# Arctan, Ln and Exp of some columns as a VectorE polynomial, and column sums by ScalarE's accumulator, in an arccos-attention kernel

## The chip, the cores and the metric

The kernel runs on one core of one Trainium2 chip. The metric is the device time of one launch in microseconds, the median of the runs shown. The engines are TensorE (PE in the rows, PEld for its weight loads), VectorE (DVE), ScalarE (ACT), GpSimd (POOL) and SyncE (SP, which issues most DMAs).

## What is computed

The reference is one transformer layer: a layer norm, an attention whose score is a power of the angle between normalized query and key, a second layer norm and a mixture of experts. The attention is what matters here:

```python
qkv = x @ w_qkv.T + b_qkv                       # x: 2 x 2048 x 256, after the layer norm
q, k = _l2norm(to_heads(q)), _l2norm(to_heads(k))   # 16 heads of 16
cos = einsum('bhsd,bhtd->bhst', q, k)
g_dist = arccos(clip(cos, -1 + 1e-7, 1 - 1e-7))
attn_score = (1.0 + g_dist) ** (-3.2)
n_r = sum(attn_score, axis=-1);  n_c = sum(attn_score, axis=-2)
k_tilde = attn_score / n_r[..., :, None] / n_c[..., None, :]
out = einsum('bhst,bhtd->bhsd', k_tilde / sum(k_tilde, axis=-1), v)
```

With 2 batches and 16 heads there are 32 score matrices of 2048 x 2048, each element of which passes through arccos and a power.

## The kernel before

The program has three blocks one after the other: the first half of the projections (about 110 us), the attention with all else laid beside it (to about 4820 us), and the last tokens' mixture of experts. The change lies in the attention.

A head's keys are split in two halves, so there are 64 **blocks** n of 1024 keys by 2048 queries. Keys are on the 128 partitions: a block is 8 tiles of 128 x 2048, that is 16384 columns in one half of the buffer `X`, which holds two blocks. The code writes n as 4 k + m, with m from 0 to 3; k runs over loops. `emit(k, m, beside)` of each engine is one step of the pipeline; `beside` names what is laid beside it: "weights" (k = 0 at m = 3, and k = 1 to 4: 17 blocks that also transpose expert weights and project second-batch tokens), "" (nothing; 15 blocks with the first three) and "tail" (k = 8 to 15: 32 blocks that also run the first batch's mixture of experts).

One block goes through these steps, each of which overwrites the tile in `X`:

- `clip` (L1198, VectorE, from PSUM): the cosine, made by TensorE (L1017) in pieces of 1024 columns through two PSUM buffers, is clipped. 16 pieces.
- `square` (L1480, GpSimd): one multiplication of a whole tile by itself, both inputs in SBUF. 8 tiles; each waits for its tile's two clips.
- `logs` (L1527, ScalarE): Ln(1 - c^2), in the pieces of `LOG_PIECES`, tiles 0 to 3 and 4 to 7; each waits for its squares.
- `halves` (L1538, ScalarE): a Sigmoid that turns this into a reciprocal root, in four pieces of two tiles. It waits for all logs, and needs another function table.
- `mult` (L1212, VectorE): the cosine, made by TensorE again, times that. 16 pieces; the first pair of tiles waits for the first Sigmoid piece.
- `angles` (L1546, ScalarE): Arctan, in three pieces (tiles 0 to 3, 4 and 5, 6 and 7); each waits for its last `mult`.
- `scores` (ScalarE): a table load, then Ln of 1 + arccos over all 16384 columns (L1554) and Exp with the factor -3.2 (L1574, two pieces of 8192).
- `values` (VectorE, for each half of the tiles): `reduce_sum` of the scores along the queries (L1222), a reciprocal (L1226), the values times it into `vp` (L1235, a multiplication with both inputs in SBUF).
- `add` (L1043, TensorE): `vp` times the scores into the head's output.

In some blocks (`summed`: tail, m = 0 and 3, second half) Exp takes the sums itself, tile by tile, in its accumulator (L1570), and VectorE makes no reduction.

Each engine's order is written out by hand. Step n issues, on VectorE: `values(n)`, 16 `mult` of block n + 1, the copy of the head's output when m is odd (L1434), what lies beside, 16 `clip` of block n + 2. On ScalarE: `scores(n)`, then `logs`, `halves` and `angles` of n + 1. On GpSimd: the 8 squares of n + 2. On TensorE: the first `mult` tile of n + 1, the adds of n, the other `mult` tiles, the cosines to be clipped of n + 2. So from one step to the next there is a ring: `mult` of n + 1, `clip` of n + 2, the last square, the last Ln piece, table load, first Sigmoid piece, `mult` of n + 2.

## Time and profile before

| | us |
|---|---|
| median of 3 runs | 5139.83 (5137.31 to 5144.29) |
| the profiled execution's own time | 5140.75 |
| its span, first to last instruction | 5139.0 |
| busy in it: ScalarE | 4788.6 (93%) |
| busy: VectorE | 4018.2 (78%) |
| busy: TensorE | 3060.0 (60%) |
| busy: GpSimd | 1943.9 (38%) |

Busy time says how much an engine did, not what set the end: for that a table is followed by the order of events in one step. In the timelines below, neighbouring instructions of the same form are merged: the first number is the start of the first in microseconds from the span's start, the second the length from there to the end of the last, xN their count, and the bracket the idle time of the engine ahead of it with what ended it.

### The profile page before, as it was taken

The page shows a single profiled execution, that of the slowest core. Times are in us where ns is not written, and L with a number is a line of the kernel's source. Part 1 is how long each engine was busy: PE and PEld are TensorE (multiplying, and loading weights), DVE is VectorE, ACT ScalarE, POOL GpSimd, SP SyncE. Part 2 cuts the span into 40 slices and gives each one's busy share as a digit, 9 for nine tenths or more (in the row PEclk, how much of TensorE's full clock was granted, in tenths as well). Part 3 has the DMA queues.
Part 4 walks back from the last instruction along what each step waited for, and adds up shares of the span by engine and source line. Part 5 has one row for each costly group of instructions (what it writes and reads, how often), then busy time and mean ns, then how long its engine had stood idle before and what let it go on. Part 6 is the DMA issues. An engine that isn't in the chain of part 4 may idle for free.

```text
span 5139.0 us, 37936 instructions
## 1 busy us (share of the span) xinstructions
PE 3060.0 (60%) x10488; PEld 820.4 (16%) x10622; DVE 4018.2 (78%) x4298; ACT 4788.6 (93%) x1261; POOL 1943.9 (38%) x678
## 2 busy tenths in 40 slices
PE   5445555555555544564457655665666566565799
PEld 3001111111111000010011111111111111111344
DVE  5778888888888877787688777877877787778577
ACT  4999999999999999999999999999999999999521
POOL 3344435543454334433443344334433443344000
PEclk8766777777777677657767678786867867686799
DMA  3000010000000000000011101010100101010200
GB/s 93 6 6 22 20 29 27 29 20 26 23 29 22 29 9 11 10 10 2 12 30 33 31 25 37 18 41 7 53 11 27 35 27 37 8 48 2 83 33 13
DMA packets 98897, 132.57 MB, mean 26 GB/s; under 512 B 37095, under 2 KB 74614, under 8 KB 98743
## 3 DMA queue, kind: packets, MB, share of 16 engines
q1 hardware_dynamic: 97167, 127.55, 8.0%
q0 software_dynamic: 576, 2.10, 0.1%
q10 hardware_dynamic: 1000, 1.31, 0.1%
q14 instruction: 112, 0.92, 0.1%
q8 instruction: 42, 0.69, 0.1%
HBM read 98.82 MB, written 31.98 MB: 25 GB/s over the span
## 4 chain that ended last, share of the span: by engine, by line
ACT 59%; issue 19%; DVE 11%; PE 8%; DMA 0%; DVEq 0%; ACTq 0%; SPq 0%
ACT X L1554 15%; ACT X L1527 12%; ACT X L1538 11%; ACT X L1546 10%; ACT X L1574 6%; PE psum L1794 3%; DVE X L1212 3%; DVE ncol L1222 3%; ACT X L1570 2%; DVE X L1198 2%; ACT L1538 1%; PE psum L1043 1%; PE psum L1017 1%; PE psum L1126 1%; PE psum L1058 1%
## 5 line engine op out<-in xcount | busy, mean ns | idle before, releaser
L1480 POOL TENSOR_TENSOR X<-X 128x2048 f32<-128x2048 f32 x504 | 1798.1, 3601 | 2082.7 <-DVE X L1198 2082.7
L1017 PE MATMUL psum<-stacks 128*128 128x512 bf16 x3962 | 1616.9, 500 | 990.1 <-DVE X L1212 464.0
L1212 DVE TENSOR_TENSOR X<-psum,X 128x1024 f32<-128x1024 f32 x1024 | 1189.0, 1220 | 467.3 <-ACT X L1538 444.0
L1198 DVE TENSOR_SCALAR X<-psum 128x1024 f32<-128x1024 f32 x1024 | 1196.9, 1219 | 133.8 <-PE psum L1017 102.8
L1043 PE MATMUL psum<-X,vp 128*32 128x512 f32 x4096 | 674.6, 822 | 978.7 <-DVE vp L1235 978.7
L1222 DVE TENSOR_REDUCE ncol<-X 128x4 f32<-128x8192 f32 x111 | 963.7, 8682 | 229.8 <-ACT X L1574 207.3
L1546 ACT ACTIVATE X<-X 128x4096 f32<-128x4096 f32 (+1 forms) x192 | 898.0, 4740 | 9.6 <-DVE X L1212 9.5
L1538 ACT ACTIVATE X<-X 128x4096 f32<-128x4096 f32 x256 | 904.8, 3605 | 0.7
L1554 ACT ACTIVATE X<-X,consts 128x16384 f32<-128x16384 f32 x64 | 892.9, 13951 | 0.8
L1527 ACT ACTIVATE X<-X,consts 128x8192 f32<-128x8192 f32 x126 | 889.7, 7108 | 0.0
L1574 ACT ACTIVATE X<-X 128x8192 f32<-128x8192 f32 x111 | 775.1, 7024 | 2.0
L1017 PEld LDWEIGHTS psum<-stacks 128*128 128x128 bf16 x4096 | 259.9, 104 | 2369.5 <-DVE X L1212 1209.7
L1043 PEld LDWEIGHTS psum<-X,vp 128*32 128x32 f32 x4096 | 155.4, 145 | 1473.7 <-DVE vp L1235 746.4
L1058 PE MATMUL psum<-V,u_t 128*128 128x512 f32 (+1 forms) x576 | 269.6, 599 | 4.4 <-DVE rows L1324 4.4
L1487 POOL CAST V<-V 128x512 bf16<-128x512 f32 x16 | 9.8, 610 | 638.8 <-DVE V L1373 638.8
L1794 PE MATMUL psum<-X 128*128 128x512 f32 (+1 forms) x576 | 248.3, 582 | 0.5 <-DVE X L1977 0.5
L1977 DVE SCALAR_TENSOR_TENSOR X<-psum,X 128x256 f32<-128x256 f32 x240 | 104.2, 479 | 62.1 <-PE psum L1794 58.1
L1324 DVE SCALAR_TENSOR_TENSOR rows<-psum,gate,rows 128x256 f32<-128x256 f32 x256 | 123.0, 481 | 24.9 <-PE psum L1058 20.2
L1058 PEld LDWEIGHTS psum<-V,u_t 128*128 128x128 f32 x576 | 113.6, 200 | 104.2 <-issue 77.1
L1794 PEld LDWEIGHTS psum<-X 128*128 128x128 f32 x576 | 109.3, 194 | 114.4 <-issue 100.7
L1570 ACT ACTIVATE X<-X 128x2048 f32<-128x2048 f32 x60 | 113.5, 1893 | 0.0
L1850 ACT ACTIVATE X<-psum 108x128 bf16<-108x128 bf16 x16 | 4.4, 277 | 92.7 <-PE psum L1784 92.7
(207 smaller groups left out, 1470.2 us busy)
## 6 DMA issues: line engine op xcount, KB each, us to landing
V<-expert_w SPq DMA_DIRECT2D x64, 512.0 KB, 3.6
stacks<-qk_parts SPq DMA_DIRECT2D x256, 64.0 KB
stacks<-qk_parts SPq DMA_DIRECT2D x62, 192.0 KB
head_out<-evac SPq DMA_DIRECT2D x32, 256.0 KB, 2.0
qk_parts<-V SPq DMA_DIRECT2D x192, 32.0 KB, 1.5
qk_parts<-X SPq DMA_DIRECT2D x42, 128.0 KB, 2.0
expert_w<-u_t SPq DMA_DIRECT2D x17, 256.0 KB, 2.6
rows<-in_L_ffn_Wr_dram SPq DMA_DIRECT2D x16, 256.0 KB, 2.8
```

What stands on the lines that cost most here:

```text
L1017: return nc.tensor.matmul(dst, stacks[:, 1, buf, keys:keys + P], stacks[:, 0, buf, q0:q0 + n], start=True, stop=True)
L1043: mm = nc.tensor.matmul(ps_sum[32 * j:32 * j + 32, :], vp[:, i, :], X[:, m % 2, i, j * 512:(j + 1) * 512], start=(m % 2 == 0 and i == 0), ...
L1198: nc.vector.tensor_scalar(X[:, m % 2, i, j * CW:(j + 1) * CW], ps_cos[j % 2], -CLIP, CLIP, ALU.max, ALU.min).then_inc(cos_ok, 1)
L1212: nc.vector.tensor_tensor(part, ps_cos[j % 2], part, ALU.mult).then_inc(cos_ok, 1)
L1222: nc.vector.reduce_sum(ncol[:, a:b], X[:, m % 2, a:b, :], AX.X).then_inc(sums_ok, 1)
L1480: nc.gpsimd.tensor_tensor(own, own, own, ALU.mult).then_inc(square_ok, 1)
L1527: nc.scalar.activation(own, own, ACT.Ln, bias=one_c, scale=-1.0).then_inc(log_ok, 1)
L1538: nc.scalar.activation(own, own, ACT.Sigmoid, scale=-0.5).then_inc(half_ok, 1)
L1546: nc.scalar.activation(own, own, ACT.Arctan).then_inc(atan_ok, 1)
L1554: nc.scalar.activation(own, own, ACT.Ln, bias=theta_c, scale=-2.0).then_inc(log2_ok, 1)
L1574: nc.scalar.activation(own, own, ACT.Exp, scale=POWER).then_inc(score_ok, 1)
L1794: mm = nc.tensor.matmul(dst, u_t[j % 2][:, kc, :], we_t[c][:, kc, :], start=(kc == 0), stop=(kc == KC - 1 and wide == 2 * D))
```

## The change

VectorE takes the first 1280 of the 2048 columns of tile 4 (`OWN`) of a block out of ScalarE's hands (768 in the tail blocks with m = 0 or 3, apart from block 32). For these columns it evaluates (1 + arccos)^-1.6 as a polynomial of degree 14 in the product that `mult` leaves, by Horner's rule, and squares it: 15 steps (`power`), the first and the one before the last with one tensor input, the other 13 with two, in `series` and `X`, both in SBUF. The last also sums what it writes. Every step waits for the one ahead of it by the semaphore `series_ok`. ScalarE's Arctan, Ln and Exp leave these columns out; all Exps are now of one tile with accumulated sums, so that `reduce_sum` is gone everywhere. Blocks 0 and 63 are left whole. The steps for block n + 1 are laid into step n: one after each of `mult` tiles 5, 6 and 7, and two after each of `clip` tiles 0 to 5. `LOG_PIECES` becomes tiles 0 to 4 and 5 to 7.

```diff
--- before.py
+++ after.py
@@ -38,6 +38,12 @@
     LN_EPS = 1e-5
     TINY = 1e-12
 
+    WIDE, NARROW, OWN = 1280, 768, 4
+    HALF_POWER = (0.22074544, 0.2747732, 0.27789333, 0.16783102, 0.04685655,
+                  -0.00211988, 0.0055489684, 0.011366735, 0.00030105538, -0.0049138735,
+                  0.000107382955, 0.00195573, 1.1141572e-05, -0.00035675603)
+    POWER_STEPS = len(HALF_POWER) + 1
+
     x_rows = x.rearrange("b s d -> (b s) d")
     out_rows = out.rearrange("b s d -> (b s) d")
 
@@ -85,6 +91,8 @@
         gate2 = sb("gate2", [P, 2, NX], fp32)
         gate2_t = sb("gate2_t", [NX, 2, P], fp32)
         small2 = sb("small2", [P, 256], fp32)
+        series = sb("series", [P, WIDE], fp32)
+        part = sb("part", [P, 1], fp32)
         ident = sb("ident", [P, P], fp32)
         identb = sb("identb", [P, P], bf16)
         consts = sb("consts", [P, 4], fp32)
@@ -624,6 +632,7 @@
         sums_ok = sem("sums_ok")
         atan_ok = sem("atan_ok")
         log2_ok = sem("log2_ok")
+        series_ok = sem("series_ok")
         score_ok = sem("score_ok")
         nc_ok = sem("nc_ok")
         vp_ok = sem("vp_ok")
@@ -710,15 +719,12 @@
         side_step = sem("side_step")
         t_in = sem("t_in")
 
-        LOG_PIECES = ((0, 4), (4, 8))
+        LOG_PIECES = ((0, 5), (5, 8))
         HALF_PIECES = ((0, 2), (2, 4), (4, 6), (6, 8))
         ATAN_PIECES = ((0, 4), (4, 6), (6, 8))
         EXP_PIECES = ((0, 4), (4, 8))
         LAST_PIECES = ((0, 4), (4, 7), (7, 8))
-
-        def summed(m, beside, piece):
-
-            return beside == "tail" and m in (0, 3) and piece == 1
+        assert OWN == EXP_PIECES[1][0]
 
         at[0] = (KC * NC * 2 - KC) * D
 
@@ -839,6 +845,17 @@
 
             return not (isinstance(k, int) and (expert(k, m) >= TOKENS or (k == 0 and m < 3)))
 
+        def powered(k, m):
+
+            return not (isinstance(k, int) and 4 * k + m in (0, NB - 1))
+
+        def width(k, m, beside):
+
+            if not powered(k, m):
+                return 0
+            late = beside == "tail" and not starts(k, m)
+            return NARROW if late and m % 4 in (0, 3) else WIDE
+
         def old_token(k, m):
 
             return not (isinstance(k, int) and k == 0)
@@ -1211,16 +1228,33 @@
                         part = X[:, m % 2, i, j * CW:(j + 1) * CW]
                         nc.vector.tensor_tensor(part, ps_cos[j % 2], part, ALU.mult).then_inc(cos_ok, 1)
 
+                def power(k, m, beside, s):
+
+                    n = 4 * k + m
+                    own = X[:, m % 2, OWN, 0:width(k, m, beside)]
+                    acc = series[:, 0:width(k, m, beside)]
+                    if s == 0:
+                        dve.wait_ge(cos_ok, mults(n, OWN))
+                        nc.vector.tensor_scalar(acc, own, HALF_POWER[-1], None, ALU.mult).then_inc(series_ok, 1)
+                        return
+                    dve.wait_ge(series_ok, (n - 1) * POWER_STEPS + s)
+                    if s < POWER_STEPS - 2:
+                        nc.vector.scalar_tensor_tensor(acc, acc, HALF_POWER[-1 - s], own, ALU.add, ALU.mult
+                                                       ).then_inc(series_ok, 1)
+                    elif s == POWER_STEPS - 2:
+                        nc.vector.tensor_scalar(acc, acc, HALF_POWER[0], None, ALU.add).then_inc(series_ok, 1)
+                    else:
+                        nc.vector.scalar_tensor_tensor(own, acc, 1.0, acc, ALU.mult, ALU.mult,
+                                                       accum_out=part[:, :]).then_inc(series_ok, 1)
+
                 def values(k, m, piece, beside):
 
                     n = 4 * k + m
                     a, b = (LAST_PIECES if ends(k, m) else EXP_PIECES)[piece]
                     dve.wait_ge(score_ok, n * len(EXP_PIECES) + piece + 1)
-                    if not ends(k, m) and summed(m, beside, piece):
-                        dve.sem_inc(sums_ok, 1)
-                    elif not ends(k, m):
-                        nc.vector.reduce_sum(ncol[:, a:b], X[:, m % 2, a:b, :], AX.X).then_inc(sums_ok, 1)
-                        dve.wait_ge(sums_ok, n * len(EXP_PIECES) + piece + 1)
+                    if a == OWN and powered(k, m):
+                        nc.vector.tensor_tensor(ncol[:, a:a + 1], ncol[:, a:a + 1], part[:, :], ALU.add).then_inc(sums_ok, 1)
+                        dve.wait_ge(sums_ok, n)
 
                     wait(dve, sum_ps, (n - 1) * BT + b)
                     nc.vector.reciprocal(vp[:, a:b, HD:HD + 1].rearrange("p t o -> p (t o)"), ncol[:, a:b]).then_inc(nc_ok, 1)
@@ -1423,9 +1457,12 @@
                         todo = []
                     for piece in range(len(LAST_PIECES if ends(k, m) else EXP_PIECES)):
                         values(k, m, piece, beside)
+                    chained = has(k, m + 1) and powered(k, m + 1)
                     if has(k, m + 1):
                         for i in range(BT):
                             mult(k, m + 1, i)
+                            if chained and i > OWN:
+                                power(k, m + 1, beside, i - OWN - 1)
                     if m % 2 == 1:
                         head = 2 * k + m // 2
                         dve.wait_ge(sum_ps, (head + 1) * KT)
@@ -1444,6 +1481,9 @@
                     for i in range(BT):
                         if has(k, m + 2):
                             clip(k, m + 2, i)
+                        if chained:
+                            for s in range(BT - OWN - 1 + 2 * i, min(BT - OWN + 1 + 2 * i, POWER_STEPS)):
+                                power(k, m + 1, beside, s)
                         if beside == "weights" and i == 4:
                             token_rows(k, m)
                         if beside == "weights" and i == 7:
@@ -1518,6 +1558,10 @@
                 def tiles(m, a, b):
                     return X[:, m % 2, a:b, :]
 
+                def rest_of(m, a, b, skipped):
+
+                    return tiles(m, a, b).rearrange("p t s -> p (t s)")[:, skipped if a == OWN else 0:]
+
                 def logs(k, m):
 
                     n = 4 * k + m
@@ -1537,12 +1581,12 @@
                         own = tiles(m, a, b)
                         nc.scalar.activation(own, own, ACT.Sigmoid, scale=-0.5).then_inc(half_ok, 1)
 
-                def angles(k, m):
+                def angles(k, m, beside):
 
                     n = 4 * k + m
                     for a, b in ATAN_PIECES:
                         act.wait_ge(cos_ok, mults(n, b - 1))
-                        own = tiles(m, a, b)
+                        own = rest_of(m, a, b, width(k, m, beside))
                         nc.scalar.activation(own, own, ACT.Arctan).then_inc(atan_ok, 1)
 
                 def scores(k, m, beside):
@@ -1550,28 +1594,19 @@
                     n = 4 * k + m
                     nc.scalar.preload_act_table_set("natural_log_exp_and_others")
                     act.wait_ge(atan_ok, (n + 1) * len(ATAN_PIECES))
-                    own = tiles(m, 0, BT)
-                    nc.scalar.activation(own, own, ACT.Ln, bias=theta_c, scale=-2.0).then_inc(log2_ok, 1)
+                    skipped = width(k, m, beside)
+                    for a, b in ((0, OWN), (OWN, BT)) if skipped else ((0, BT),):
+                        own = rest_of(m, a, b, skipped)
+                        ins = nc.scalar.activation(own, own, ACT.Ln, bias=theta_c, scale=-2.0)
+                    ins.then_inc(log2_ok, 1)
                     act.wait_ge(log2_ok, n + 1)
-                    if ends(k, m):
-
-                        act.wait_ge(vp_ok, n * len(EXP_PIECES))
-                        for a, b in LAST_PIECES:
-                            for i in range(a, b):
-                                own = X[:, m % 2, i, :]
-                                ins = nc.scalar.activation(own, own, ACT.Exp, scale=POWER, accum_out=ncol[:, i:i + 1])
-                            ins.then_inc(score_ok, 1)
-                        return
-                    for piece, (a, b) in enumerate(EXP_PIECES):
-                        if summed(m, beside, piece):
-                            act.wait_ge(vp_ok, n * len(EXP_PIECES))
-                            for i in range(a, b):
-                                own = X[:, m % 2, i, :]
-                                ins = nc.scalar.activation(own, own, ACT.Exp, scale=POWER, accum_out=ncol[:, i:i + 1])
-                            ins.then_inc(score_ok, 1)
-                            continue
-                        own = tiles(m, a, b)
-                        nc.scalar.activation(own, own, ACT.Exp, scale=POWER).then_inc(score_ok, 1)
+
+                    wait(act, vp_ok, n * len(EXP_PIECES))
+                    for a, b in LAST_PIECES if ends(k, m) else EXP_PIECES:
+                        for i in range(a, b):
+                            own = X[:, m % 2, i, skipped if i == OWN else 0:]
+                            ins = nc.scalar.activation(own, own, ACT.Exp, scale=POWER, accum_out=ncol[:, i:i + 1])
+                        ins.then_inc(score_ok, 1)
 
                 def emit(k, m, beside):
                     scores(k, m, beside)
@@ -1587,7 +1622,7 @@
                     if has(k, m + 1):
                         logs(k, m + 1)
                         halves(k, m + 1)
-                        angles(k, m + 1)
+                        angles(k, m + 1, beside)
 
                 def first_square(i):
                     act.wait_ge(cos_ok, clips(0, i))
@@ -1621,7 +1656,7 @@
                 first_logs(6)
                 first_logs(7)
                 halves(0, 0)
-                angles(0, 0)
+                angles(0, 0, "")
                 periods(act, emit)
 
 
```

On VectorE, a step without work beside it (step 1 of the attention) is this before. L1212 is `mult`, L1198 `clip`, L1222 the reduction; the last three rows come again for the second half.

```order
L1212 TENSOR_TENSOR X<-psum,X 128x1024 x16
L1198 TENSOR_SCALAR X<-psum 128x1024 x16
L1222 TENSOR_REDUCE ncol<-X 128x4
L1226 RECIPROCAL vp<-ncol 128x4
L1235 TENSOR_TENSOR vp<-V,vp 128x4x16
```

The same stretch after begins so (L1229 is `mult`, L1215 `clip`, L1238 the polynomial's first step, L1242 the next twelve).

```order
L1229 TENSOR_TENSOR X<-psum,X 128x1024 x12
L1238 TENSOR_SCALAR series<-X 128x1280
L1229 TENSOR_TENSOR X<-psum,X 128x1024 x2
L1242 SCALAR_TENSOR_TENSOR series<-series,X 128x1280
L1229 TENSOR_TENSOR X<-psum,X 128x1024 x2
L1242 SCALAR_TENSOR_TENSOR series<-series,X 128x1280
L1215 TENSOR_SCALAR X<-psum 128x1024 x2
L1242 SCALAR_TENSOR_TENSOR series<-series,X 128x1280 x2
```

The last two rows come five times, and the stretch ends as follows.

```order
L1215 TENSOR_SCALAR X<-psum 128x1024 x2
L1245 TENSOR_SCALAR series<-series 128x1280
L1247 SCALAR_TENSOR_TENSOR X,part<-series 128x1280
L1215 TENSOR_SCALAR X<-psum 128x1024 x4
L1260 RECIPROCAL vp<-ncol 128x4
L1269 TENSOR_TENSOR vp<-V,vp 128x4x16
L1256 TENSOR_TENSOR ncol<-ncol,part 128x1
```

So two reductions left the end of the step, and fifteen polynomial steps came between its `mult` and `clip` pieces, twelve of them between clips.

On ScalarE, one step from table load to table load before:

```order
L1538 ACT_TABLE_LOAD
L1538 ACTIVATE X<-X 128x4096 x4
L1546 ACTIVATE X<-X 128x8192
L1546 ACTIVATE X<-X 128x4096 x2
L1551 ACT_TABLE_LOAD
L1554 ACTIVATE X<-X,consts 128x16384
L1574 ACTIVATE X<-X 128x8192 x2
L1527 ACTIVATE X<-X,consts 128x8192 x2
```

And after:

```order
L1582 ACTIVATE X<-X 128x4096 x4
L1590 ACTIVATE X<-X 128x8192
L1590 ACTIVATE X<-X 128x2816
L1590 ACTIVATE X<-X 128x4096
L1595 ACT_TABLE_LOAD
L1600 ACTIVATE X<-X,consts 128x8192
L1600 ACTIVATE X<-X,consts 128x6912
L1608 ACTIVATE X,ncol<-X 128x2048 x4
L1608 ACTIVATE X,ncol<-X 128x768
L1608 ACTIVATE X,ncol<-X 128x2048 x3
L1571 ACTIVATE X<-X,consts 128x10240
L1571 ACTIVATE X<-X,consts 128x6144
```

One Arctan piece and the second half of Ln are 1280 columns shorter, Exp is eight instructions with an accumulator in place of two, and the last Ln piece ahead of the Sigmoid is three tiles in place of four.

## Rows read from the trace of the kernel before

**Rows 1.** The page, busy time, share and instructions of each engine.
```profile
PE 3060.0 (60%) x10488; PEld 820.4 (16%) x10622; DVE 4018.2 (78%) x4298; ACT 4788.6 (93%) x1261; POOL 1943.9 (38%) x678
```
**Rows 2.** Timeline of ScalarE, one step with nothing beside it.
```profile
2053.39 1.28 ACT L1538 ACT_TABLE_LOAD   x1
2054.68 14.14 ACT L1538 ACTIVATE X<-X 128x4096 f32<-128x4096 f32 x4
...
2084.07 13.95 ACT L1554 ACTIVATE X<-X,consts 128x16384 f32<-128x16384 f32 x1
2098.05 13.95 ACT L1574 ACTIVATE X<-X 128x8192 f32<-128x8192 f32 x2
2111.91 14.12 ACT L1527 ACTIVATE X<-X,consts 128x8192 f32<-128x8192 f32 x2
```
**Rows 3.** Timeline of VectorE in the same step.
```profile
2058.49 18.83 DVE L1212 TENSOR_TENSOR X<-psum,X 128x1024 f32<-128x1024 f32 x16 [7.27 <-ACT X L1538]
2077.24 0.68 DVE L1434 COPY evac<-psum 128x512 f32<-128x512 f32 x1
2077.83 18.82 DVE L1198 TENSOR_SCALAR X<-psum 128x1024 f32<-128x1024 f32 x16
```
**Rows 4.** Timeline of GpSimd in the same step.
```profile
2080.26 28.50 POOL L1480 TENSOR_TENSOR X<-X 128x2048 f32<-128x2048 f32 x8 [44.84 <-DVE X L1198]
```
**Rows 5.** First table load of block 1 and that of block 63, timeline of ScalarE.
```profile
226.17 1.28 ACT L1538 ACT_TABLE_LOAD   x1
...
4755.86 1.28 ACT L1538 ACT_TABLE_LOAD   x1
```
**Rows 6.** Timeline of all engines where GpSimd and two-input VectorE work meet.
```profile
3278.72 3.60 POOL L1480 TENSOR_TENSOR X<-X 128x2048 f32<-128x2048 f32 x1
...
3281.68 0.73 DVE L1235 TENSOR_TENSOR vp<-V,vp 128x64 f32<-128x64 f32 x1 [0.26 <-DVE vp L1226]
...
4831.09 2.34 POOL L1674 TENSOR_TENSOR X<-X 128x1024 f32<-128x1024 f32 x1
4831.86 1.85 DVE L1877 SCALAR_TENSOR_TENSOR X<-X 128x256 f32<-128x256 f32 x1 [7.45 <-DMA X<-evac]
```
**Rows 7.** The same at another place, timelines of GpSimd and VectorE.
```profile
492.35 7.60 POOL L1480 TENSOR_TENSOR X<-X 128x2048 f32<-128x2048 f32 x2
495.60 0.90 DVE L1411 TENSOR_TENSOR rows<-rows,u_t 128x512 f32<-128x512 f32 x1
```
**Rows 8.** Lines L1235, L1324, L1249, L434: count, shortest/median/longest ns, first and last start.
```profile
L1235 DVE TENSOR_TENSOR vp<-V,vp x129: 174/226/726, 214.2 to 4817.0; 128x64 f32<-128x64 f32 x127, 128x48 f32<-128x48 f32 x1, 128x16 f32<-128x16 f32 x1
L1324 DVE SCALAR_TENSOR_TENSOR rows<-psum,gate,rows x256: 475/483/487, 2740.0 to 4813.2; 128x256 f32<-128x256 f32 x128
L1249 DVE SCALAR_TENSOR_TENSOR V<-V x1: 675/675/675, 2586.5 to 2586.5; 64x512 f32<-64x512 f32 x1
L434 DVE TENSOR_SCALAR X<-X x16: 402/408/423, 16.0 to 65.7; 128x256 f32<-128x256 f32 x16
```
**Rows 9.** Timeline of VectorE in a tail step: clips with gathers between.
```profile
3390.71 2.35 DVE L1198 TENSOR_SCALAR X<-psum 128x1024 f32<-128x1024 f32 x2
3392.97 1.00 DVE L1324 SCALAR_TENSOR_TENSOR rows<-psum,gate,rows 128x256 f32<-128x256 f32 x2
3394.28 2.35 DVE L1198 TENSOR_SCALAR X<-psum 128x1024 f32<-128x1024 f32 x2 [0.30 <-DVE rows L1324]
```
**Rows 10.** Timeline of GpSimd in the same stretch: two squares.
```profile
3393.14 7.17 POOL L1480 TENSOR_TENSOR X<-X 128x2048 f32<-128x2048 f32 x2 [39.55 <-DVE X L1198]
```
**Rows 11.** Timeline of VectorE in a weights step: first token work, first clip behind it.
```profile
911.40 0.42 DVE L1356 BATCH_NORM_STATS2 small<-V 128x6 f32<-128x256 f32 x1
...
917.48 9.41 DVE L1198 TENSOR_SCALAR X<-psum 128x1024 f32<-128x1024 f32 x8
```
**Rows 12.** Timeline of VectorE in a tail step: first side work, first clip behind it.
```profile
3537.59 0.15 DVE L1272 TENSOR_TENSOR small<-small 128x2 f32<-128x2 f32 x1
...
3543.51 18.56 DVE L1198 TENSOR_SCALAR X<-psum 128x1024 f32<-128x1024 f32 x16
```
**Rows 13.** Timeline of ScalarE in a tail step: an Exp with accumulator.
```profile
3348.82 1.89 ACT L1570 ACTIVATE X<-X 128x2048 f32<-128x2048 f32 x1
```

## The prediction, made before the changed kernel had run

> **What bounds the kernel now.** I read the page's busy times first [rows 1]: ScalarE stands at 93%, VectorE at 78%, TensorE at 60%, GpSimd at 38%. Then the timelines of one plain step, engine by engine. In ScalarE's [rows 2] each instruction begins where the one before it ends: Sigmoid, Arctan, table load, Ln, Exp, Ln, without a gap. The 62 steps from the first table load of block 1 to that of block 63 take 4755.86 - 226.17 = 4529.7 us, 73.06 each [rows 5]. So ScalarE sets the pace, and what is taken from it counts only as long as nothing else becomes slower than 73 us.
>
> The second thing to see is the ring that passes through VectorE. Its 16 mults start 3.81 us after the Sigmoid's start (2054.68 to 2058.49) and take 18.75 us to the next instruction; the copy takes 0.59; the 16 clips end 18.82 us after their start [rows 2, 3]. GpSimd starts on a tile as soon as its clips are done and needs 3.6 us a tile [rows 4], and the last Ln piece, the table load and the Sigmoid come behind its last tile. In the plain step the ring has slack: clips end at 2096.65, squares at 2108.76, and Ln begins only at 2111.91.
>
> **What leaves ScalarE.** A column costs 0.833 ns there: 13.95 us for 16384 [rows 2]. 1280 columns less are 1.07 us each in Arctan and Ln; Ln gets one instruction more (0.1, as two Lns of 8192 take 14.12 against 13.95 for one of 16384). Exp becomes eight of 1.89 us [rows 13] less 1.07, that is 14.1 against 13.95. Together 1.8 us less in a wide step, 1.2 in a narrow one: 48 x 1.8 + 14 x 1.2 = 103 us if ScalarE went on setting the pace.
>
> **What comes to VectorE.** The reductions that it loses stood where it waited for Exp anyway, outside the ring. The polynomial's fifteen steps go into the ring. A step with two SBUF inputs took 675 ns for 512 columns, one with a single input 408 for 256 [rows 8]. From L1235 (226 for 64 columns) to L1249 it is 1.0 ns a column, in the clips 1.15 with all fixed cost (18.82 us for 16 times 1024); I take 1.04, so that 1280 columns are 675 + 768 x 1.04 = 1475 ns, and the single-input steps the same (408 + 1024 x 1.04 = 1473). The bounds for a step are 1.44 (1.0 ns a column from L1249) and 1.55 (483 ns for 256 columns of L1324, the rest at 1.04). Each overlaps the instruction ahead by 0.09 us if it needn't wait for it (2.35 long, the next starts at 2.26 [rows 9]) and starts some 0.15 behind it if it must.
>
> **GpSimd and two-input steps.** This decides the size. A VectorE multiplication with both inputs in SBUF, 64 columns, starts at 3281.68 beside a square and ends at 3282.41: 0.08 behind the square's end at 3282.32 [rows 6]. Its median is 226 ns, here it took 730. L1877, a step of the new steps' kind with 256 columns, started 0.77 us into a GpSimd multiplication, took 1.85 us and ended 0.28 behind that one's end at 4831.09 + 2.34, as if it had read nothing before. It goes both ways [rows 7]: a multiplication met two squares, waited for the first (ending near 495.95) and ended 0.55 later, and the pair of squares took 7.60 in place of 7.17 [rows 10]. So the second square stood still while VectorE read. With one input in PSUM there is no such wait: 256 gathers lie between 475 and 487 ns [rows 8], many beside squares [rows 9, 10]. I conclude that a GpSimd square and a VectorE step with two SBUF inputs exclude each other, whole instruction by whole instruction.
>
> Now the stretch behind a clip tile. The first of the two steps starts 0.09 before the clips end and has read its columns 1.25 us after that end (1.475 - 0.09 less the 0.12 to 0.14 by which the square took over ahead of the other's recorded end [rows 7]: 7.60 - 7.17 = 0.43 behind 495.95, against 0.55). The square, ready 0.08 after the clips (3393.06 to 3393.14 [rows 9, 10]), takes over. The second step can't ask before the first one's result is there, 0.15 after its end, so it finds GpSimd busy until 1.25 + 3.6 = 4.85, and ends 1.35 later, at 6.2. The next clips follow. A tile thus takes 2.35 + 6.1 = 8.45 us where it took 2.3.
>
> **The sum, plain wide step.** Mults with three steps, GpSimd idle: 18.75 + 3 x 1.385 = 22.9. Copy, every second step: 0.3. Clips: 6 x 8.45 + 4.6 for the last two tiles, + 0.15 for the sum's read-out (bounds 0 and 0.19) = 55.5. Then two squares, 7.25 from the sixth tile's end, which is 5.0 from the last clip's; the Ln of 6144 columns 5.4; table load 1.3; Sigmoid to mult 3.81: 15.6 with 0.1 between. Total 94.3 us, against 73.06. ScalarE would then stand waiting for squares for over 20 us a step. The values and TensorE's adds behind them (two of 5.3 us) end about when the next Sigmoid begins and stay hidden; their cover is thin.
>
> With work beside: in the 17 weights steps the token work between mults and clips (917.48 - 911.40 = 6.1 [rows 11]) was hidden by ScalarE and now is in the ring: 100.4. In the tail I take 5.9 for the side work at m = 0, 1 and 2 (3543.51 - 3537.59, measured at m = 1 [rows 12]): 99.9 and 100.5 for the first two. For m = 2 and 3 the chain is narrow (0.94 us a step) and a gather of 1.31 (3392.97 to 3394.28 [rows 9]) follows each tile: a tile takes 2.35 + 0.71 + 3.6 + 0.81 - 0.09 + 1.31 = 8.7, the clip stretch 58.2, the mults 21.3, the way back 14.3: 99.7 and 94.4. Four tail steps: 394.5.
>
> 62 steps: 15 x 94.3 + 17 x 100.4 + 7 x 394.5 + 200.4 (the last two that have a chain) = 6083. That is 1553 us more than 4529.7. The profiled execution's own time was 5140.75, 0.9 above the median, so 5139.8 + 1553 = about **6690 us**. TensorE's clock is left out: it has more slack than before.
>
> **Rivals.**
> - *VectorE keeps its turn for both steps of a pair* (GpSimd too slow to step in within 0.15 us). Then a square runs beside the next clips, and a tile takes 3.6 + 1.35 + 0.15 + 1.475 - 0.14 = 6.4. The step falls by 12.4 to 81.9: 5920 us. For it speaks the short gap; against it [rows 7], where the waiting engine took over at once.
> - *No exclusion for these steps.* A tile takes 5.3, a step 75.2, still over 73.06, since the ring alone then has 18.75 + 18.5 + 15.6 + fifteen steps of 1.45: 5510 us. Against it stand the three meetings of [rows 6, 7].
> - *Faster: ScalarE stays the bound.* The ring must come under 71.2 us, which needs fifteen steps in under 18 us and no wait for GpSimd, 1.2 us a step, below any row. It would give 5140.75 - 103 = 5040 us.
> - *No change.* The same with steps near 1.3 us, so that the gain is given back: about 5140.
> - *Two-input steps at half rate.* Each of the 13 two-input steps would take 1.33 us more (0.8 in narrow blocks): 48 x 17.3 + 14 x 10.4 = 976 more, 7670 us. L1249 with 675 ns for 512 columns [rows 8] speaks against it; that no row here has such a step with a sum is what keeps it alive. The Trainium skill, "Vector Engine (DVE) Microarchitecture Reference", section "Points that are easy to get wrong", states such a rule: two SBUF sources that aren't bf16 halve this instruction's throughput, as no port is left for reading back the accumulator. By that rule the time would be this rival's; the trace doesn't agree for a step without a sum.
>
> **How the numbers follow.** Own forecast 70%; VectorE keeps its turn 11%; no exclusion 8%; half rate 4%; faster 4%; no change 3%. Within the forecast's own case the time lies between 6500 and 6900: steps of 1.44 to 1.55 move it by 30 us down and 70 up, a square that gets in ahead of the first step adds 0.4 a tile or 150 us, and late values could add a microsecond or two a step. The range of 5900 to 6900 takes in the first rival. About 0.2% is what a measurement of this kernel can tell from no change: faster 0.04, same 0.03, slower 0.93.
>
> **What would show it.** In the profile after: steps of 94 us between table loads in plain stretches; ScalarE's idle time, some 1500 us, in front of its Ln at L1571, ended by GpSimd; in each pair behind a clip the first polynomial step near 1.5 us and the second near 5, ending 1.35 behind a square; squares that start right behind the clips but take about 4.8 on the record. If the second step is as short as the first, the exclusion is wrong; if squares run beside the next clips, the order of turns is. If the ring is right but VectorE's steps are shorter or longer, only the size moves. Steps of 2.8 us would be the half rate.

## The result and the profile after

The changed kernel took **6617.02 us** (median of four runs, 6615.60 to 6617.65) against 5139.49 for the kernel before: 1.2873 times as long, 95% interval 1.2851 to 1.2895. The profiled execution took 6617.62 us with a span of 6615.8. The forecast was 6690 us, with a range of 5900 to 6900.

From its page: first the busy times, which answer to [rows 1], then groups of instructions (count | busy us, mean ns of one | idle us just before them, and what ended it).

```profile
PE 3320.2 (50%) x10488; PEld 869.6 (13%) x10622; DVE 5594.5 (85%) x5241; ACT 4709.3 (71%) x2100; POOL 2332.8 (35%) x678
...
L1520 POOL TENSOR_TENSOR X<-X 128x2048 f32<-128x2048 f32 x504 | 2153.2, 4279 | 3216.1 <-DVE X L1215 3216.1
...
L1571 ACT ACTIVATE X<-X,consts 128x10240 f32<-128x10240 f32 x126 | 897.2, 7122 | 1476.2 <-POOL X L1520 1476.2
...
L1229 DVE TENSOR_TENSOR X<-psum,X 128x1024 f32<-128x1024 f32 x1024 | 1198.2, 1219 | 607.7 <-ACT X L1582 598.6
```

ScalarE, at 93% before, is down to 71%. It stands idle 1476.2 us in front of its Ln at L1571, and each of these waits is ended by a square of GpSimd. The whole program became 1476.9 us longer (6617.62 - 5140.75), so this one wait is as large as the whole loss; the 79.3 us that ScalarE has less to do are given back in other waits. GpSimd waits in its turn for VectorE's clips (L1215), and VectorE's mults for ScalarE's Sigmoid: the ring sets the pace now.

No wait on GpSimd is listed for VectorE itself: it looks 85% busy. The time hides in the length of its instructions. VectorE's groups with different shapes kept apart:

```profile
L1242 DVE SCALAR_TENSOR_TENSOR series<-series,X 128x1280 f32<-128x1280 f32 x576 | 1629.4, 2829 | 8.3
L1242 DVE SCALAR_TENSOR_TENSOR series<-series,X 128x768 f32<-128x768 f32 x168 | 389.5, 2319 | 2.4
L1247 DVE SCALAR_TENSOR_TENSOR X<-series 128x1280 f32<-128x1280 f32 x48 | 229.0, 4770 | 1.7
L1247 DVE SCALAR_TENSOR_TENSOR X<-series 128x768 f32<-128x768 f32 x14 | 59.3, 4235 | 0.5
L1238 DVE TENSOR_SCALAR series<-X 128x1280 f32<-128x1280 f32 x48 | 39.2, 817 | 0.0
L1245 DVE TENSOR_SCALAR series<-series 128x768 f32<-128x768 f32 x14 | 7.7, 550 | 0.0
```

A step of 1280 columns takes 1.48 us where nothing hinders it (next fence), 2.83 on the mean. With 1.48 and 0.94 us for undisturbed wide and narrow steps (1.49 and 0.94 at L1247), the four upper rows hold about 776 + 231 + 158 + 46 = 1211 us of waiting, recorded as work.

One plain step, VectorE, GpSimd and ScalarE (start us, duration us, engine, line, operation, shapes, count, idle time ahead); these answer to [rows 2 to 4]:

```profile
2669.58 0.82 DVE L1238 TENSOR_SCALAR series<-X 128x1280 f32<-128x1280 f32 x1
2672.58 1.48 DVE L1242 SCALAR_TENSOR_TENSOR series<-series,X 128x1280 f32<-128x1280 f32 x1
...
2678.24 2.35 DVE L1215 TENSOR_SCALAR X<-psum 128x1024 f32<-128x1024 f32 x2
2680.50 6.29 DVE L1242 SCALAR_TENSOR_TENSOR series<-series,X 128x1280 f32<-128x1280 f32 x2
2686.71 2.34 DVE L1215 TENSOR_SCALAR X<-psum 128x1024 f32<-128x1024 f32 x2
...
2722.86 0.81 DVE L1245 TENSOR_SCALAR series<-series 128x1280 f32<-128x1280 f32 x1
2723.70 4.77 DVE L1247 SCALAR_TENSOR_TENSOR X<-series 128x1280 f32<-128x1280 f32 x1
```
```profile
2680.66 4.78 POOL L1520 TENSOR_TENSOR X<-X 128x2048 f32<-128x2048 f32 x1 [35.70 <-DVE X L1215]
2689.13 4.78 POOL L1520 TENSOR_TENSOR X<-X 128x2048 f32<-128x2048 f32 x1 [3.69 <-DVE X L1215]
...
2723.01 4.11 POOL L1520 TENSOR_TENSOR X<-X 128x2048 f32<-128x2048 f32 x1 [3.69 <-DVE X L1215]
2730.82 7.16 POOL L1520 TENSOR_TENSOR X<-X 128x2048 f32<-128x2048 f32 x2 [3.70 <-DVE X L1215]
```
```profile
2626.34 8.83 ACT L1571 ACTIVATE X<-X,consts 128x10240 f32<-128x10240 f32 x1 [10.09 <-POOL X L1520]
2645.00 5.42 ACT L1571 ACTIVATE X<-X,consts 128x6144 f32<-128x6144 f32 x1 [9.84 <-POOL X L1520]
2650.43 1.28 ACT L1582 ACT_TABLE_LOAD   x1
...
2743.45 1.28 ACT L1582 ACT_TABLE_LOAD   x1
```

Beside the mults, with GpSimd idle, a step takes 1.48. Behind a tile of clips two take 6.29: the square is ready 0.07 us after the clips, lets the first step read to its end (its record says 4.78 where a square takes 3.6), and then holds the second one up. The pair ends at 2686.79, 1.35 behind the square's end at 2685.44. Clips come every 8.47 us (2678.24 to 2686.71), and the step from table load to table load takes 93.02 here. The square at 2723.01, behind the single-input step L1245, shows 4.11: it stood still half a microsecond for a step with only one input in SBUF. All 48 squares behind a wide L1245 show this.

### The profile page after: what moved, and what is told of

Its sections match the earlier page's. It is cut to its first block, busy times and chain, and to the rows that moved or that the text cites. A ratio compares the mean times of both kernels' runs of the same rounds, so it can differ in the third digit from the quotient of the medians.

```text
span 6615.8 us, 40439 instructions
## 1 busy us (share of the span) xinstructions
PE 3320.2 (50%) x10488; PEld 869.6 (13%) x10622; DVE 5594.5 (85%) x5241; ACT 4709.3 (71%) x2100; POOL 2332.8 (35%) x678
## 4 chain that ended last, share of the span: by engine, by line
issue 47%; POOL 25%; DVE 16%; ACT 5%; PE 5%; POOLq 1%; DMA 0%; DVEq 0%; SPq 0%; ACTq 0%
POOL X L1520 25%; DVE X L1229 6%; DVE X L1215 4%; DVE series L1242 3%; PE psum L1829 3%; ACT X L1582 2%; ACT X L1571 1%; PE psum L1034 1%; ACT L1582 1%; PE psum L1075 0%; POOLq L1518 0%; POOL V L1531 0%; PE psum L1794 0%; ACT X L1608 0%; ACT X L1600 0%
## 5 line engine op out<-in xcount | busy, mean ns | idle before, releaser
L1034 PE MATMUL psum<-stacks 128*128 128x512 bf16 x3962 | 1879.0, 571 | 3030.2 <-DVE X L1215 2278.3
L1520 POOL TENSOR_TENSOR X<-X 128x2048 f32<-128x2048 f32 x504 | 2153.2, 4279 | 3216.1 <-DVE X L1215 3216.1
L1242 DVE SCALAR_TENSOR_TENSOR series<-series,X 128x1280 f32<-128x1280 f32 (+1 forms) x744 | 2018.9, 2714 | 10.7
L1571 ACT ACTIVATE X<-X,consts 128x10240 f32<-128x10240 f32 x126 | 897.2, 7122 | 1476.2 <-POOL X L1520 1476.2
L1229 DVE TENSOR_TENSOR X<-psum,X 128x1024 f32<-128x1024 f32 x1024 | 1198.2, 1219 | 607.7 <-ACT X L1582 598.6
L1215 DVE TENSOR_SCALAR X<-psum 128x1024 f32<-128x1024 f32 x1024 | 1199.3, 1213 | 56.2 <-PE psum L1034 29.9
L1608 ACT ACTIVATE X<-X 128x2048 f32<-128x2048 f32 (+2 forms) x512 | 909.9, 1778 | 6.6
L1590 ACT ACTIVATE X<-X 128x8192 f32<-128x8192 f32 (+2 forms) x192 | 843.0, 4430 | 55.0 <-DVE X L1229 55.0
L1600 ACT ACTIVATE X<-X,consts 128x6912 f32<-128x6912 f32 (+2 forms) x126 | 844.1, 6745 | 0.8
L1060 PE MATMUL psum<-X,vp 128*32 128x512 f32 x4096 | 546.0, 692 | 144.4 <-DVE vp L1269 144.3
L1247 DVE SCALAR_TENSOR_TENSOR X<-series 128x1280 f32<-128x1280 f32 (+1 forms) x62 | 288.3, 4649 | 2.1
L1269 DVE TENSOR_TENSOR vp<-V,vp 128x64 f32<-128x64 f32 x129 | 115.1, 892 | 20.6 <-DVE vp L1260 19.5
```

The lines of the kernel that those rows point to most:

```text
L1034: return nc.tensor.matmul(dst, stacks[:, 1, buf, keys:keys + P], stacks[:, 0, buf, q0:q0 + n], start=True, stop=True)
L1060: mm = nc.tensor.matmul(ps_sum[32 * j:32 * j + 32, :], vp[:, i, :], X[:, m % 2, i, j * 512:(j + 1) * 512], start=(m % 2 == 0 and i == 0), ...
L1215: nc.vector.tensor_scalar(X[:, m % 2, i, j * CW:(j + 1) * CW], ps_cos[j % 2], -CLIP, CLIP, ALU.max, ALU.min).then_inc(cos_ok, 1)
L1229: nc.vector.tensor_tensor(part, ps_cos[j % 2], part, ALU.mult).then_inc(cos_ok, 1)
L1242: nc.vector.scalar_tensor_tensor(acc, acc, HALF_POWER[-1 - s], own, ALU.add, ALU.mult).then_inc(series_ok, 1)
L1520: nc.gpsimd.tensor_tensor(own, own, own, ALU.mult).then_inc(square_ok, 1)
```

## Experiments

Step times of every kernel, as means from the starts of the Sigmoid's table loads: the 15 plain steps, the 17 weights steps, the four kinds of tail step, and the sum of all 62. The time of sums_alone is the median of four runs and that of fit of six; the other variants have one run each. Between the changed kernel and its variants, the difference of the sums is that of the times within 4.1 us. The kernel before spends some 6 us more than most others behind the last step (383.1 us in its profile, 376.7 in the changed kernel's, 377.6 in fit's), where the work is the same in all; why is open.

| kernel | time | plain | weights | tail m = 0, 1, 2, 3 | 62 steps |
|---|---|---|---|---|---|
| before | 5139.49 | 72.70 | 73.29 | 73.10, 72.77, 73.31, 73.31 | 4529.7 |
| after | 6617.02 | 92.65 | 98.94 | 101.66, 99.22, 96.98, 93.44 | 6011.7 |
| psum_chain | 6370.85 | 76.38 | 98.99 | 101.45, 99.18, 96.96, 93.41 | 5766.1 |
| ahead_of_clips | 5836.88 | 81.47 | 89.03 | 89.16, 88.02, 79.05, 75.07 | 5232.0 |
| half_width | 6089.96 | 83.28 | 89.70 | 92.00, 89.87, 91.51, 87.76 | 5483.9 |
| one_input_squares | 5832.97 | 79.42 | 86.09 | 89.26, 86.23, 85.05, 81.39 | 5223.9 |
| no_squares | 5255.45 | 72.22 | 77.48 | 78.48, 74.93, 73.94, 72.30 | 4651.5 |
| pointer_scalar | 6626.44 | 92.73 | 99.12 | 102.03, 99.32, 97.22, 93.55 | 6022.1 |
| sums_alone | 5200.28 | 74.02 | 74.03 | 74.46, 74.14, 74.04, 74.03 | 4594.1 |
| fit | 5125.26 | 71.64 | 73.80 | 73.09, 72.77, 73.31, 73.31 | 4522.4 |

**The polynomial's sum in PSUM (psum_chain).** Steps, columns and order stay; in plain blocks, where three PSUM banks are free, one of the two inputs is no longer in SBUF.

```diff
-                    acc = series[:, 0:width(k, m, beside)]
+                    last = acc = series[:, 0:width(k, m, beside)]
+                    if beside == "" and s < POWER_STEPS - 1:
+                        acc = psum[:, 5:8, :].rearrange("p a n -> p (a n)")[:, 0:width(k, m, beside)]
...
-                        nc.vector.tensor_scalar(acc, acc, HALF_POWER[0], None, ALU.add).then_inc(series_ok, 1)
+                        nc.vector.tensor_scalar(last, acc, HALF_POWER[0], None, ALU.add).then_inc(series_ok, 1)
```

> In the 15 steps without work beside, the polynomial's running value lies in three PSUM banks that are free there; only its last two steps end in SBUF. Theory (a GpSimd square and a VectorE step with two SBUF inputs exclude each other): the second step of a pair no longer waits, a tile with its pair takes 5.35 us in place of 8.47, only the last pair still waits for one square (7.3), and such a step of the pipeline falls from 92.4 or 93.0 us to about 77.6; 15 of them make 225 us, total near 6390. Rival (the second step is long for another reason of its own, such as its wait for the first or its two tensor inputs): nothing but the memory changes, pairs stay near 6.2 us, total 6617. Both: the other 47 steps are unchanged.

Measured: 6370.85 us, plain steps 76.38 in place of 92.65, all others as they were. VectorE and GpSimd, timelines:

```profile
2626.20 3.02 DVE L1244 SCALAR_TENSOR_TENSOR psum<-psum,X 128x1280 f32<-128x1280 f32 x2
...
2652.16 1.48 DVE L1247 TENSOR_SCALAR series<-psum 128x1280 f32<-128x1280 f32 x1
2653.68 3.59 DVE L1249 SCALAR_TENSOR_TENSOR X<-series 128x1280 f32<-128x1280 f32 x1
```
```profile
2626.36 3.60 POOL L1522 TENSOR_TENSOR X<-X 128x2048 f32<-128x2048 f32 x1 [35.47 <-DVE X L1215]
...
2652.33 3.60 POOL L1522 TENSOR_TENSOR X<-X 128x2048 f32<-128x2048 f32 x1 [1.59 <-DVE X L1215]
```

The pair takes 3.02 for 6.29 and the square beside it 3.60 for 4.78. The last step, whose inputs both lie in SBUF, still waits: 3.59 for 1.49. Where the inputs lie decides, not how much VectorE has to do. The same holds for the single-input step: with its input in PSUM (L1247 here) the square behind it takes 3.60, with its input in SBUF it took 4.11.

**The chain moved ahead of the clips (ahead_of_clips).** The same 15 steps, all where GpSimd has nothing to do.

```diff
+                    if chained:
+                        for s in range(BT - OWN - 1, POWER_STEPS):
+                            power(k, m + 1, beside, s)
...
-                        if chained:
-                            for s in range(BT - OWN - 1 + 2 * i, min(BT - OWN + 1 + 2 * i, POWER_STEPS)):
-                                power(k, m + 1, beside, s)
```

> The twelve polynomial steps that stood behind clip tiles are put one behind the other, ahead of the first clip, where GpSimd has nothing to do; the work is the same. Theory: each step takes 1.5 us and 0.15 to the next, the chain some 19 us; clips go back to 18.8 us, the squares end 31 us behind the first clip's start, and a plain step takes about 83 us; total near 5900. Rival (the steps are slow wherever they stand, or only their place in the ring from mult to mult counts): a plain step stays at 92 us or becomes longer, as all clips and squares now start later; total 6617 or more.

Measured: 5836.88 us, plain steps 81.47. VectorE's timeline:

```profile
2418.13 16.73 DVE L1242 SCALAR_TENSOR_TENSOR series<-series,X 128x1280 f32<-128x1280 f32 x11
...
2435.76 1.49 DVE L1247 SCALAR_TENSOR_TENSOR X<-series 128x1280 f32<-128x1280 f32 x1
2437.18 0.08 DVE L1247 DVE_READ_ACCUMULATOR X<-series 128x1 f32 x1
```

Eleven dependent steps take 16.73: one every 1.52, 0.04 us after the other. The step with the sum takes 1.49 and 0.08 for the read-out. So nothing runs at half rate; what is long in the kernel after is waiting. The chain then lies wholly in the ring, and the step remains 9 us over the one before.

**Half the columns (half_width).** The wait should follow the square and not the step.

```diff
-    WIDE, NARROW, OWN = 1280, 768, 4
+    WIDE, NARROW, OWN = 640, 384, 4
```

> Half the columns: 640, and 384 in the narrow blocks. Theory (exclusion by whole instructions): the second step of a pair still waits for a whole square of 3.6 us, so a tile with its pair falls only from 8.47 to 7.1 us, a plain step from 92.7 to about 83.6; total near 6100. Rival (what is added to the ring is in proportion to the polynomial's columns): the 39 us that a plain step has beyond mults, clips and the way back are halved, a plain step takes about 73, total near 5490.

Measured: 6089.96 us, plain steps 83.28. VectorE's timeline:

```profile
2355.16 0.81 DVE L1242 SCALAR_TENSOR_TENSOR series<-series,X 128x640 f32<-128x640 f32 x1
2361.16 4.95 DVE L1242 SCALAR_TENSOR_TENSOR series<-series,X 128x640 f32<-128x640 f32 x2
```

Half the columns take the step alone from 1.48 to 0.81, but the pair only from 6.29 to 4.95. The 1.34 saved are the two halves of own work; the 3.6 for the square stay.

**Another instruction on GpSimd (one_input_squares).** A copy with one input stands in place of the squares.

```diff
-                    pool.wait_ge(cos_ok, clips(4 * k + m, i))
+                    hold(pool, cos_ok, clips(4 * k + m, i))
...
-                    nc.gpsimd.tensor_tensor(own, own, own, ALU.mult).then_inc(square_ok, 1)
+                    nc.gpsimd.tensor_copy(own, own).then_inc(square_ok, 1)
```

> GpSimd copies each tile onto itself in place of squaring it (the square is left out): one input in place of two; by the 610 ns for 512 columns of such a copy elsewhere, about 2.2 us a tile. Theory (any GpSimd instruction excludes a two-input VectorE step): the second step of a pair still ends 1.35 us behind the copy's end, a tile takes about 7.1 us. Rival (it takes two inputs on both sides): the second step is as short as the first, a tile takes 5.3 us.

Measured: 5832.97 us, plain steps 79.42. VectorE and GpSimd, timelines:

```profile
2593.43 4.58 DVE L1242 SCALAR_TENSOR_TENSOR series<-series,X 128x1280 f32<-128x1280 f32 x2
```
```profile
2593.68 2.98 POOL L1520 COPY X<-X 128x2048 f32<-128x2048 f32 x1 [34.73 <-DVE X L1215]
...
2633.57 1.90 POOL L1520 COPY X<-X 128x2048 f32<-128x2048 f32 x1 [3.78 <-DVE X L1215]
```

The copy takes 1.90 alone (I had put it at 2.2) and 2.98 beside a pair; the pair takes 4.58, that is 1.56 over the undisturbed 3.02. So a one-input copy on GpSimd excludes a VectorE step as a two-input square does.

**Squares cut to one column (no_squares).** How much would be left without them.

```diff
-                    own = X[:, m % 2, i, :]
+                    own = X[:, m % 2, i, 0:1]
```

> GpSimd's squares cut to one of 2048 columns (the square is left out for the others), all else as in the changed kernel. Theory: without exclusion, and with the squares' time off the ring as well, plain steps come down to ScalarE's 70.9 us, but steps with work beside stay above that, about 75.5 in the weights stage and 71 to 77 in the tail, since the polynomial's 21 us remain between mults and clips; total about 5190, still above before. Rival (the exclusion alone made it slow): all steps at 71 us, total about 5030.

Measured: 5255.45 us, plain steps 72.22, weights steps 77.48: above the 5190 expected, far below the 6617. VectorE and ScalarE, timelines:

```profile
2296.24 3.01 DVE L1242 SCALAR_TENSOR_TENSOR series<-series,X 128x1280 f32<-128x1280 f32 x2
```
```profile
2292.09 3.62 ACT L1590 ACTIVATE X<-X 128x4096 f32<-128x4096 f32 x1 [1.12 <-DVE X L1229]
...
2324.30 14.12 ACT L1571 ACTIVATE X<-X,consts 128x10240 f32<-128x10240 f32 x2
```

With both inputs in SBUF a pair takes 3.01, as with PSUM: 1361.6 us of the 1477.5 lost go with the squares. This is the exclusion and the squares' own place in the ring together: in the step shown above, the last square ends 4.9 us behind the last clip. ScalarE is the bound again in plain steps; the 70.9 I had forecast for these lacked the 1.12 us that its last Arctan now waits for the mults, since three polynomial steps stand between them. Even so a plain step gains only half a microsecond over the kernel before, and the steps with token or side work stay longer than they were (all but the tail's at m = 3, 72.30 for 73.31).

**Constants from an SBUF column (pointer_scalar).** The single-input steps had taken 0.82 us where I had said 1.47, from L434's 408 ns for 256 columns [rows 8]; L434 takes its scalars from SBUF. If that made L434 slow, the same should happen here.

```diff
-                        nc.vector.tensor_scalar(acc, own, HALF_POWER[-1], None, ALU.mult).then_inc(series_ok, 1)
+                        nc.vector.tensor_scalar(acc, own, one_c, None, ALU.mult).then_inc(series_ok, 1)
...
-                        nc.vector.tensor_scalar(acc, acc, HALF_POWER[0], None, ALU.add).then_inc(series_ok, 1)
+                        nc.vector.tensor_scalar(acc, acc, one_c, None, ALU.add).then_inc(series_ok, 1)
```

> The polynomial's two single-input steps take their constant from a column of SBUF (1.0, which changes two coefficients) in place of the instruction. Theory (a single-input step runs at twice the pace with a constant in the instruction, and at one column a cycle with one from SBUF, as L434 before): these steps go from 0.81 to 1.47 us in wide blocks and from 0.55 to 0.94 in narrow ones, total 75 us more, about 6690. Rival (it is the SBUF source and the size that make it fast): 0.81 stays, total 6617.

Measured: 6626.44 us; my theory's 6690 falls. VectorE's groups, shapes apart:

```profile
L1238 DVE TENSOR_SCALAR series<-X,consts 128x1280 f32<-128x1280 f32 x48 | 42.1, 877 | 0.0
L1245 DVE TENSOR_SCALAR series<-series,consts 128x768 f32<-128x768 f32 x14 | 8.5, 610 | 0.0
```

A scalar from SBUF costs 60 ns whatever the width (877 for 817, 610 for 550); the pace is the same, 267 ns for 512 columns, 0.52 ns each. At that pace L434's 256 columns are 133 of its 408 ns, so its time was mostly fixed cost. L434 takes two such scalars: with the 150 ns that the widths leave as fixed cost, an estimate is 150 + 2 x 60 + 133 = 403.

**The sums alone (sums_alone).** No polynomial, every column sum by ScalarE's accumulator.

```diff
-            return not (isinstance(k, int) and 4 * k + m in (0, NB - 1))
+            return False
```

> ScalarE's part alone: no polynomial, all 16384 columns of every block by ScalarE, all column sums by its accumulator, no reduction on VectorE, log pieces of five and three tiles. Theory: ScalarE sets the pace again and pays 1.3 us a step for eight Exps with accumulator in place of two (0.65 where half of them had it before): 73.95 us a step as in the first step of the changed kernel, total about 5200 to 5215. Rival (the loss of the reductions or the new pieces are part of what slowed the kernel): clearly above 5250.

Measured: 5200.28 us, 1.0104 times the kernel before (5145.58 beside these runs; 1.0087 to 1.0121), plain steps of 74.02. Eight Exps with a sum every 1.89 us are 15.1 us for 13.95 [rows 2, 13]; that is 1.2 of the 1.32 per plain step. VectorE's busy time falls to 3201.2 us, yet this half of the change costs time by itself, since ScalarE is the bound.

**A smaller version (fit).** From the kernel before: 1152 columns in 12 plain blocks alone, the polynomial's sum in PSUM, five steps ahead of the clips and ten behind the last, and the Ln pieces split 5 and 3.

```diff
-        LOG_PIECES = ((0, 4), (4, 8))
+        LOG_PIECES = ((0, 5), (5, 8))
...
+            return 1 <= m <= 3 and (k == 0 if isinstance(k, int) else beside == "")
...
+                    acc = psum[:, 5:8, :].rearrange("p a n -> p (a n)")[:, 0:WIDE]
...
+                    if chained:
+                        for s in range(FIRST):
+                            power(k, m + 1, beside, s)
                     for i in range(BT):
                         if has(k, m + 2):
                             clip(k, m + 2, i)
+                        if chained and i == BT - 1:
+                            for s in range(FIRST, POWER_STEPS):
+                                power(k, m + 1, beside, s)
```

> The kernel before, with the polynomial in 12 blocks alone (1 to 3 and the last three of each group of four in 20 to 31), whose steps have no work beside: 1152 columns, running value in three free PSUM banks, five steps ahead of the clips and ten behind them, so that no step stands between clips and only the last has two SBUF inputs. All other blocks as before; log pieces of five and three tiles. Theory (what counts is the ring from mult to mult and the exclusion): ScalarE keeps the pace; such a step falls by 0.96 in Arctan, 0.86 in Ln, less 0.24 in Exp, to about 71.1 us; 12 x 1.6 = 19 us less than before, total about 5120. Rival (values and TensorE's adds now come too late for the next mults): 72.5 us or more a step, total 5137 or above.

Measured: 5125.26 us, 0.9962 times the kernel before (5142.64 beside these runs; 0.9950 to 0.9975): a small gain, clear of noise. The steps account for 7.3 us of it (4529.7 to 4522.4); the rest lies behind the last step and can't be put down to the polynomial. VectorE and ScalarE, timelines:

```profile
1718.94 5.57 DVE L1245 SCALAR_TENSOR_TENSOR psum<-psum,X 128x1152 f32<-128x1152 f32 x4
1724.41 18.82 DVE L1218 TENSOR_SCALAR X<-psum 128x1024 f32<-128x1024 f32 x16
1743.15 11.16 DVE L1245 SCALAR_TENSOR_TENSOR psum<-psum,X 128x1152 f32<-128x1152 f32 x8
...
1770.43 18.84 DVE L1232 TENSOR_TENSOR X<-psum,X 128x1024 f32<-128x1024 f32 x16 [12.02 <-ACT X L1594]
```
```profile
1693.97 1.28 ACT L1594 ACT_TABLE_LOAD   x1
...
1765.33 1.28 ACT L1594 ACT_TABLE_LOAD   x1
```

The clips keep their 18.82 us, the ten late steps lie where VectorE waited for the next Sigmoid, and 12.02 us of waiting are left. The twelve steps fall from 72.65 to between 71.26 and 71.36, where 71.1 was expected. The weights steps rise from 73.29 to 73.80 and take back over half of that. There ScalarE's Arctan waits 18.2 us for the mults, for 9.5 before, which is the whole rise, and the mults wait 30.8 us for TensorE, for 21.6; why TensorE comes later is open.

## The prediction, step by step

- **Which engine bounds.** Right: the gain on ScalarE counted for nothing. Its busy time fell by 79.3 us (4788.6 to 4709.3) where I had 103; with 1476 us of idle time that changes nothing.
- **Exclusion, whole instruction by whole instruction, and the order of turns.** Right. A tile was to take 8.45 and took 8.47; the second step was to end 1.35 behind the square and did; squares were to show about 4.8 and show 4.78. Removing either side of the meeting (inputs in PSUM, no squares, another place) removed the wait, so this cause is shown. Only the condition was drawn too narrowly: a step with a single input in SBUF holds a square up too (4.11 for 3.60). The sum had treated the last pair like the others, and so loses nothing by it.
- **A two-input step of 1280 columns, 1475 ns.** Right: 1.48. The narrow one, 0.94, too.
- **The single-input steps, "the same".** This is the step that failed. They took 0.82 and 0.81 us in wide blocks and 0.55 in narrow ones, for 1.475 and 0.94. Two in each chain: 48 x 1.33 + 14 x 0.78 = 75 us, and 6690 - 6617 is 73; that the two lie so close is in part luck, as other terms cancel (see the sum). Their row gave one size, 408 ns for 256 columns; for each further column I took 1.04 ns, the pace of the two-input steps and of the clips from PSUM, and these steps pay 0.52. The Trainium skill, "VectorE: DVE Perf Modes", section "The perf-mode tier table (the rule you actually need)", lists an fp32 operation of this kind in SBUF at double pace, 2048 columns in 1227 ns; the 817 ns for 1280 agree with it.
- **A dependent step 0.15 us behind.** Too large: 0.04 between long steps. It cost the forecast nothing behind the clips, because the square had been waiting and took over when the first step had read; it would have mattered for a chain without squares.
- **The sum.** Plain steps 92.65 for 94.3, weights 98.94 for 100.4, the four tail steps 391.3 for 394.5; 62 steps 6011.7 for 6083. The single-input steps are 1.33 of each wide step's difference. In the tail two errors cancel in part: m = 0 came 1.8 higher, with the first such step at 109.13, where ScalarE waited once, 36.4 us, for the side work that VectorE now does late (this step alone lifts the mean of the eight by 1.1); m = 2 came 2.7 lower, of which 0.78 is explained.
- **Thin cover of values and adds.** It held: VectorE stands waiting for the Sigmoid ahead of the mults (598.6 us at L1229).
- **TensorE left out.** Right: its mean granted clock fell from 0.740 to 0.646 of full speed, and a matmul of the cosines took 571 ns on the mean for 500, but VectorE's clips and mults waited only 29.9 and 7.2 us in all for it, for 102.8 and 21.6 before.
- **The rivals.** "VectorE keeps its turn" and "no exclusion" had tiles of 6.4 and 5.3; the rows show 8.47. The mean of 2.83 us at L1242 is the very number that was to show half rate, but it is waiting: half rate for two-input steps falls with 1.48, and with 1.49 for the step with a sum, the form that no row of before had. On the rule that the prediction cites from the Trainium skill, "Vector Engine (DVE) Microarchitecture Reference", section "Points that are easy to get wrong", the measurement decides: this case's fp32 steps show no halving, with or without a sum.

## What to carry to other kernels

Work moved from the bounding engine to one that looks free is priced in the ring that passes through the free engine, and by what it meets there: here fifteen VectorE steps that take 21 us alone (13 x 1.48 + 2 x 0.82) waited another 20, six times 3.3, for GpSimd. Slack in the ring took about half of these 41, and the step became 20 us longer. Look in the trace for the rare places where the two kinds of work already overlap, as the three meetings of [rows 6, 7] foretold the wait. Take a duration from one size only where a second size of the same form shows how much of it is fixed, and if such work must be moved, keep one input of a two-input step in PSUM or place it where the other engine rests.

## What the hardware showed beyond that

- A VectorE step with one SBUF input, written to SBUF, ran at 0.52 ns a column, with its constant in the instruction or in SBUF. With its input in PSUM 1280 columns took 1.48 us in place of 0.81 (psum_chain).
- Waiting for the other engine is recorded as busy time: 1211 us here, and a square's 3.6 us show as 4.78. A group's mean far over the same form's undisturbed duration is the sign. The Trainium skill, "GPSIMD Engine Reference", section "1. Specifications", states that contention for SBUF between the two engines arises with VectorE instructions in a 2-port perf mode or with two SBUF inputs; the pairs at 3.02 (one input in PSUM) and 6.29 (both in SBUF) agree. No row names the mode of the single-input step that held a square up (4.11), but it ran at half the time per column of the two-input steps, 0.52 ns for 1.04.
- The exclusion isn't the square's alone: a copy of 1.90 us held the second step up in the same way.
